# A fused attention, Mamba-2 and cross-attention kernel: the second softmax's exponential moves to the untransposed scores, most constants load behind the first spread, and the slots are renumbered

## The chip, the cores and the metric

The kernel runs on one core of one Trainium2 chip. The metric is device time in microseconds of the whole execution. Five engines have queues of their own and meet only through semaphores: TensorE (PE in the profile; PEld is its weight load), VectorE (DVE), ScalarE (ACT), GpSimd (POOL) and SyncE (SP, which here only issues DMAs). Each engine works its queue in order: an instruction that waits holds up everything behind it on that engine.

## The reference, cut to what matters

There are 32 sequences of 128 tokens with 256 features, all in float32. Three blocks follow each other.

```python
# 1: distance-aware causal self-attention of 16 heads, then a feed-forward layer of 1024
scores = q @ k.T / sqrt(dk)
p0 = softmax(where(allow, scores, NEG)) * allow
dist = sqrt(clip((sum(p0) - cumsum(p0)) * |i - j|, 0))
scores = scores * clip(exp(dist * gamma), 1e-5, 1e5)
x = layer_norm(query + softmax(where(allow, scores, NEG)) @ v @ Wo.T + bo)
x = layer_norm(x + relu(x @ W1.T + b1) @ W2.T + b2)
# 2: a Mamba-2 block (input projection, causal conv of 4 taps, silu, selective scan, gated norm, output)
# 3: cross-attention of 8 heads, without the causal mask
scores = einsum('bqhd,bkhd->bhqk', q, k) / sqrt(dh)
scores = where(pad_mask, -1e9, scores)
p = softmax(scores, axis=-1)
out = h + einsum('bhqk,bkhd->bqhd', p, v) @ Wo
```

The change touches the softmax of block 3, the start of the program, and the order of everything.

## The kernel before, in words

Sequences are worked two at a time, so there are 16 pairs. The work of a pair is cut into some 130 named steps, and each step has a position: `AT[name]`, a slot number between 0 and 255. 64 slots make an iteration; a step at slot 96 is done in slot 32 of the iteration after the one in which its pair began (lag 1). So a full iteration holds self-attention of pair i, the feed-forward layer of pair i-1, the Mamba block of pair i-1 or i-2 and the cross-attention of pair i-3. `run()` writes the queue of one engine: for each slot, for lags 3, 2, 1, 0, and in each lag cross, Mamba, feed-forward, self-attention, every step whose slot it is. A position thus only decides the order on its own engine; when a step starts is left to the semaphores. Steps that come in eight units (two sequences times four groups of four heads) repeat every 6 slots, the four units of cross-attention every 9. Iterations 0 to 3 and the last three are written out, 4 to 15 are a loop; `EDGE` gives other positions for pair 0, pair 14 (-2) and pair 15 (-1).

The steps that the text speaks of, with their engine and line:

- Self-attention, per unit u: `score` (PE L1235, L1242), `max1` (DVE L954), `take` (ACT L669), `exp1` (ACT L675), `scan` (DVE L959), `dist` (POOL L582), `log`, `root`, `eff` (ACT L684, L689, L693), `dec` (DVE L968), `max2` (DVE L974), `less2` (POOL L571), `turn` (PE L1205, a transposition), `exp2` (ACT L698), `av` (PE L1262), `out` (DVE L980).
- Start of a pair: `qp`, `kp`, `vp` project (PE L1172), `q`, `k`, `ql`, `kl` evacuate, and `spread()` on SP writes q and k to DRAM and reads them back in another layout (L478 to L488); unit 0's `score` waits for that.
- Feed-forward: `t_att`, `wo`, `s1` (DVE L994), `rs1` (ACT L646), `cen1` (DVE L925), `t_x1` (PE L1198), `x1b` (POOL L595, L598), `x1_hi`, `x1_lo`, `up0` to `up3`, `relu0` to `relu3`, `down0`, `down1` (PE L1292).
- Mamba: `taps` (DVE L1052, six instructions), `clip` (DVE L1056), `xc` (DVE L1059), `gscan` (DVE L1068), `zev` (ACT L768, L769), `cb` (PE L1351), `cbev` (ACT L798).
- Cross-attention, per unit v: `score3` (PE L1395, L1399), `max3` (DVE L1118: the negated row maximum), `less3` (ACT L822: score minus maximum, an Identity with bias, four instructions of 128 columns), `turn3` (PE L1205), `exp3` (ACT L828: Exp of the transposed scores from PSUM to SBUF), `av3` (PE L1413), `co` (DVE L1126, L1128). All of a unit's PSUM results share one bank, `cross`, so the next `score3` waits for `co` of the unit before. For the last two pairs each unit has a bank of its own.

At the start SP issues the first pair's inputs with the first weights (`LOADS_W`, `LOADS_A`), then three of the 30 transfers in `LOADS` (the two halves of `w1` and `w2`), then the first spread, then the other 27. `ALL_LOADED` is the count that all 30 give; ScalarE waits for it in slot 32 of iteration 0 (L638), VectorE in slot 34, TensorE in slot 46, GpSimd in slot 63. VectorE scales the key weights (L860, L862) before the first projection.

## Time and profile before

| | us |
|---|---|
| median of 3 runs | 1385.44 (1382.78 to 1387.41) |
| the profiled execution's own time | 1388.63 |
| its span | 1386.8 |
| PE busy | 1233.0 (89%) |
| ACT busy | 1153.3 (83%) |
| DVE busy | 1123.8 (81%) |
| POOL busy | 500.3 (36%) |

The span runs from the first to the last instruction. From 268.9 us to 1212.5 us every stretch of 78.5 to 78.8 us holds the same work: that is one full iteration. What lies ahead of it is the filling of the pipeline, what lies behind it the emptying. A busy share is an average over all of that, so it doesn't say which engine sets the time of an iteration; the idle time of each engine inside one iteration, and what ended it, does.

### The profile page before, as it was taken

The numbers are of one execution on the slowest core, as the hardware profiler recorded it, in microseconds if no ns is written. First come the engines' busy times: TensorE is split into PE (matmuls) and PEld (weight loads), VectorE is DVE, ScalarE is ACT, GpSimd is POOL, SyncE is SP. The second block draws the span as 40 slices with busy tenths as digits, with TensorE's granted clock in tenths as the row PEclk, the third lists the DMA queues.
The fourth block names the chain that finished last, engine by engine and source line by source line (L and its number), as shares of the span: only waits on it lengthen the run. The fifth ranks groups of instructions, "written<-read, shape, count | busy, mean of one in ns | idle before, by whom it ended". The sixth has DMA issues, their size and how long they took to land.

```text
span 1386.8 us, 24897 instructions
## 1 busy us (share of the span) xinstructions
PE 1233.0 (89%) x7616; PEld 1063.2 (77%) x7616; DVE 1123.8 (81%) x2185; ACT 1153.3 (83%) x2949; POOL 500.3 (36%) x387
## 2 busy tenths in 40 slices
PE   3678789898989999898989999898999999898876
PEld 2557587787979788787969788787978788787765
DVE  2857797979899897989889797979889797977462
ACT  2768788989898998989899898989899898986453
POOL 4335342434434243443434243343434343340100
PEclk7568899999999999999999999999999999999998
DMA  8130403040311313040310313040220304000010
GB/s 272 58 114 26 127 1 107 32 130 31 119 41 38 108 36 106 30 129 30 103 56 23 106 46 113 30 129 30 86 73 23 106 30 129 30 23 32 16 39 8
DMA packets 49927, 95.91 MB, mean 69 GB/s; under 512 B 5728, under 2 KB 40032, under 8 KB 43488
## 3 DMA queue, kind: packets, MB, share of 16 engines
q1 hardware_dynamic: 47200, 78.53, 18.5%
q10 hardware_dynamic: 2688, 16.91, 3.1%
q8 instruction: 19, 0.31, 0.1%
q14 instruction: 20, 0.16, 0.0%
HBM read 74.32 MB, written 21.10 MB: 69 GB/s over the span
## 4 chain that ended last, share of the span: by engine, by line
PE 57%; DVE 14%; issue 10%; DMA 7%; POOL 6%; ACT 4%; SPq 2%; DVEq 0%; POOLq 0%; ACTq 0%
PE mamba L1172 9%; PE ffn L1292 7%; PE cross L1172 5%; PE ffn L1172 5%; PE attn_out L1262 5%; PE mamba L1338 4%; DMA ks<-k_d 4%; PE scores L1172 3%; PE turned L1205 3%; PE cross L1413 3%; PE cross L1399 3%; POOL dec L571 3%; DVE e L959 2%; DVE acc L1052 2%; DMA k_d<-hT 2%
## 5 line engine op out<-in xcount | busy, mean ns | idle before, releaser
L582 POOL TENSOR_TENSOR dec<-e,distg 128x512 f32<-128x512 f32 x128 | 165.6, 1294 | 383.1 <-DVE e L959 294.1
L571 POOL TENSOR_TENSOR dec<-dec,m 128x512 f32<-128x512 f32 x128 | 143.3, 1119 | 239.1 <-DVE m L974 239.1
L684 ACT ACTIVATE dec<-dec,tiny_c,rz 128x128 f32<-128x128 f32 x512 | 214.7, 525 | 8.1 <-POOL dec L582 6.0
L959 DVE TENSOR_TENSOR_SCAN e<-keep,e 128x516 f32<-128x516 f32 x128 | 165.4, 1292 | 1.5 <-ACT e L675 1.5
L675 ACT ACTIVATE e<-scores,m 128x128 f32<-128x128 f32 x512 | 150.4, 416 | 0.0
L1262 PE MATMUL attn_out<-v,e 128*128 128x102 f32 x1024 | 140.6, 282 | 3.9 <-ACT e L698 3.7
L1052 DVE SCALAR_TENSOR_TENSOR acc<-mamba,convw,acc 128x254 f32<-128x254 f32 (+2 forms) x288 | 115.7, 471 | 32.2 <-ACT acc L749 32.2
L1262 PEld LDWEIGHTS attn_out<-v,e 128*128 128x128 f32 x1024 | 133.5, 200 | 8.3 <-ACT e L698 5.0
L968 DVE SCALAR_TENSOR_TENSOR dec<-dec,sc 128x512 f32<-128x512 f32 x128 | 107.6, 840 | 28.3 <-ACT dec L693 28.0
L1292 PE MATMUL ffn<-w,hT 128*128 128x256 f32 x512 | 115.9, 380 | 0.2 <-DVE hT L1007 0.2
L1205 PE MATMUL turned<-ident,dec 128*128 128x128 f32 x512 | 81.8, 285 | 37.1 <-POOL dec L571 37.0
L669 ACT ACTIVATE sc<-scores 128x512 f32<-128x512 f32 x128 | 78.8, 615 | 33.3 <-DVE m L954 33.3
L1292 PEld LDWEIGHTS ffn<-w,hT 128*128 128x128 f32 x512 | 95.0, 190 | 11.9 <-issue 0.4
L954 DVE TENSOR_REDUCE m<-scores 128x4 f32<-128x512 f32 x128 | 87.1, 680 | 17.3 <-PE scores L1242 16.8
L1205 PEld LDWEIGHTS turned<-ident,dec 128*128 128x128 f32 x512 | 62.6, 149 | 44.7 <-issue 41.8
L1172 PE MATMUL mamba<-xnT,win 128*128 128x256 f32 x384 | 93.5, 388 | 0.7 <-ACT xnT L735 0.7
L1242 PE MATMUL scores<-ks,qs 128*128 128x256 f32 x256 | 78.2, 389 | 16.5 <-DMA ks<-k_d 16.3
L698 ACT ACTIVATE e<-turned 128x512 f32<-128x512 f32 x128 | 77.8, 608 | 17.3 <-PE turned L1205 16.9
L974 DVE TENSOR_REDUCE m<-dec 128x4 f32<-128x512 f32 x128 | 86.8, 678 | 3.4
L689 ACT ACTIVATE dec<-dec 128x512 f32<-128x512 f32 x128 | 83.1, 649 | 1.3
L693 ACT ACTIVATE dec<-dec 128x512 f32<-128x512 f32 x128 | 82.1, 642 | 1.7
L613 POOL TENSOR_TENSOR ez<-zc,ez 128x512 f32<-128x512 f32 x32 | 49.0, 1531 | 95.0 <-ACT ez L775 95.0
(222 smaller groups left out, 3361.9 us busy)
## 6 DMA issues: line engine op xcount, KB each, us to landing
qs<-q_d SPq DMA_DIRECT2D x16, 1024.0 KB, 5.7
ks<-k_d SPq DMA_DIRECT2D x64, 256.0 KB, 5.3
decay_all<-decay_d ACTq DMA_DIRECT2D x16, 1024.0 KB, 4.5
q_d<-hT SPq DMA_DIRECT2D x16, 512.0 KB, 2.8
k_d<-hT SPq DMA_DIRECT2D x16, 512.0 KB, 3.1
xT<-in_xT SPq DMA_DIRECT2D x16, 256.0 KB, 2.6
cT<-in_cR SPq DMA_DIRECT2D x16, 256.0 KB, 2.9
xin<-in_x SPq DMA_DIRECT2D x16, 256.0 KB, 5.8
```

Of the source, the lines that this page charges most:

```text
L571: V.tensor_tensor(out_, in_, m.unsqueeze(2).broadcast_to([P, 4, P]), ALU.subtract).then_inc(done.sem, 1)
L582: V.tensor_tensor(d, e0[:, u % 2, :, 0:P], heads(distg[:, u % 4, :]), ALU.mult).then_inc(distanced.sem, 1)
L675: last = S.activation(e0[:, u % 2, n_, 1:P + 1], scores[u % 2][:, n_ * P:(n_ + 1) * P], ACT.Exp, bias=m1[:, u % 2, n_:n_ + 1])
L684: last = S.activation(part, part, ACT.Ln, bias=tiny_c[:], scale=rz[:, u % 2, n_:n_ + 1])
L954: V.tensor_reduce(m1[:, u % 2, :], heads(scores[u % 2][:]), AX, ALU.max, negate=True).then_inc(maxed.sem, 1)
L959: V.tensor_tensor_scan(e, keep[:], e, 0.0, ALU.mult, ALU.add).then_inc(cumulated.sem, 1)
L968: V.scalar_tensor_tensor(dec0[:, u % 2, :], dec0[:, u % 2, :], 1e-5, sc0[:, u % 4, :], ALU.max, ALU.mult).then_inc(decayed.sem, 1)
L1052: V.scalar_tensor_tensor(o, x_[:, :, 0:P - back], convw[:, m, k:k + 1], o, ALU.mult, ALU.add).then_inc(tap_done.sem, 1)
L1172: last = M.matmul(out_, w, x_, start=(n_ == 0), stop=(n_ == len(terms) - 1))
L1205: last = M.transpose(bank_[:, n_ * P:(n_ + 1) * P], src[:, n_ * P:(n_ + 1) * P], ident[:])
L1262: last = M.matmul(attn_out[:, at_:at_ + WIDE0 * (DH0 + 1)], e1[:, u % 2, n_ * P:(n_ + 1) * P], v0[:, b, hd:hd + WIDE0, :].rearrange("q n d ...
L1292: last = M.matmul(ffn[:, b * D:(b + 1) * D], hT[:, k, b * P:(b + 1) * P], w2[:, k, :], start=(k == 0), stop=(k == FM - 1))
```

## The change: what it does

1. `less3` on ScalarE is now Exp with the same bias, so the exponential is taken before the transposition. `exp3` is now a `tensor_copy` from PSUM to SBUF on VectorE; ScalarE's `exp3` is gone. Instructions per unit: ScalarE one less, VectorE one more.
2. The key weights and bias are scaled by ScalarE instead of VectorE.
3. All 30 transfers of `LOADS` are issued behind the first spread, and behind a wait until the spread of q has landed.
4. `AT` and `EDGE` have new positions.

The diff, with `AT` whole and `EDGE` cut to a few lines:

```diff
AT = {
-    "qp": 0, "q": 0, "kp": 1, "k": 3, "vp": 30, "v": 35, "score": 15, "max1": 16, "take": 19, "exp1": 20, "scan": 23,
-    "recip": 25, "dist": 7, "log": 28, "root": 29, "eff": 30, "dec": 31, "max2": 32, "less2": 15, "turn": 36,
-    "exp2": 37, "av": 41, "out0": 60, "out1": 83, "t_att": 88, "attT": 90, "wo": 96, "xb": 69, "s1": 94, "rs1": 96,
-    "cen1": 96, "x1b": 80, "t_x1": 98, "x1_hi": 99, "x1_lo": 100, "up0": 106, "relu0": 105, "up1": 107, "relu1": 107,
-    "up2": 111, "relu2": 112, "up3": 117, "relu3": 115, "down0": 118, "down1": 125, "s2": 127, "rs2": 129,
-    "cen2": 129, "x2": 112, "sq": 132, "xn": 134, "t_xn": 136, "xnT": 136, "resid": 142, "xbc0": 138, "conv0": 142,
-    "taps0": 140, "xbc1": 144, "conv1": 146, "taps1": 146, "xbc2": 148, "conv2": 152, "taps2": 155, "dt": 150,
-    "dt_raw": 154, "dt_pos": 154, "dt_abs": 156, "dt_exp": 157, "dt_log": 157, "sp": 157, "decay": 158,
-    "decay_store": 160, "decay_load": 164, "esig0": 143, "clip0": 144, "lnsig0": 147, "sigm0": 148, "xc0": 167,
-    "esig1": 157, "clip1": 159, "lnsig1": 162, "sigm1": 171, "xc1": 172, "esig2": 159, "clip2": 163, "lnsig2": 170,
-    "sigm2": 173, "xc2": 175, "z0": 161, "zev0": 166, "z1": 165, "zev1": 175, "zclip0": 169, "zclip1": 181,
-    "zlog0": 181, "zsig0": 186, "zlog1": 184, "zsig1": 190, "zs0": 166, "zs1": 173, "cb": 175, "cbev": 179,
-    "gscan0": 166, "gscan1": 169, "gscan2": 177, "gscan3": 182, "mix0": 181, "mix1": 184, "xt0": 178, "xtok0": 182,
-    "xt1": 182, "xtok1": 184, "y0": 186, "yskip0": 185, "ygate0": 187, "y1": 188, "yskip1": 189, "ygate1": 193,
-    "sqy0": 191, "sqy1": 194, "rsg": 197, "yt0": 190, "yT0": 193, "yt1": 194, "yT1": 194, "wout": 200, "h": 200,
-    "k1": 195, "k1ev": 196, "v1": 201, "v1ev": 205, "mom3": 201, "rs3": 201, "cen3": 201, "t_h": 205, "xh3T": 205,
-    "q1": 206, "q1ev": 207, "score3": 210, "max3": 210, "less3": 212, "turn3": 214, "exp3": 213, "av3": 217,
-    "co": 216, "t_co": 246, "coT": 247, "wo1": 250, "res": 249, "ql": 2, "kl": 5,
+    "qp": 0, "q": 0, "kp": 0, "k": 3, "vp": 28, "v": 35, "score": 15, "max1": 16, "take": 19, "exp1": 20, "scan": 23,
+    "recip": 25, "dist": 9, "log": 28, "root": 29, "eff": 30, "dec": 31, "max2": 32, "less2": 16, "turn": 36,
+    "exp2": 37, "av": 41, "out0": 60, "out1": 83, "t_att": 90, "attT": 91, "wo": 96, "xb": 68, "s1": 94, "rs1": 96,
+    "cen1": 96, "x1b": 81, "t_x1": 98, "x1_hi": 100, "x1_lo": 100, "up0": 106, "relu0": 105, "up1": 108, "relu1": 107,
+    "up2": 110, "relu2": 113, "up3": 117, "relu3": 116, "down0": 118, "down1": 125, "s2": 128, "rs2": 129,
+    "cen2": 130, "x2": 114, "sq": 134, "xn": 133, "t_xn": 136, "xnT": 135, "resid": 140, "xbc0": 138, "conv0": 139,
+    "taps0": 139, "xbc1": 145, "conv1": 145, "taps1": 147, "xbc2": 147, "conv2": 151, "taps2": 157, "dt": 151,
+    "dt_raw": 152, "dt_pos": 154, "dt_abs": 155, "dt_exp": 156, "dt_log": 157, "sp": 157, "decay": 159,
+    "decay_store": 159, "decay_load": 163, "esig0": 143, "clip0": 140, "lnsig0": 148, "sigm0": 152, "xc0": 160,
+    "esig1": 154, "clip1": 153, "lnsig1": 158, "sigm1": 170, "xc1": 172, "esig2": 158, "clip2": 166, "lnsig2": 169,
+    "sigm2": 173, "xc2": 177, "z0": 161, "zev0": 169, "z1": 166, "zev1": 176, "zclip0": 169, "zclip1": 181,
+    "zlog0": 185, "zsig0": 185, "zlog1": 187, "zsig1": 188, "zs0": 168, "zs1": 174, "cb": 179, "cbev": 176,
+    "gscan0": 166, "gscan1": 169, "gscan2": 177, "gscan3": 183, "mix0": 182, "mix1": 183, "xt0": 180, "xtok0": 183,
+    "xt1": 181, "xtok1": 184, "y0": 188, "yskip0": 186, "ygate0": 187, "y1": 188, "yskip1": 189, "ygate1": 195,
+    "sqy0": 189, "sqy1": 197, "rsg": 197, "yt0": 191, "yT0": 195, "yt1": 197, "yT1": 197, "wout": 200, "h": 200,
+    "k1": 196, "k1ev": 198, "v1": 202, "v1ev": 203, "mom3": 201, "rs3": 201, "cen3": 202, "t_h": 205, "xh3T": 203,
+    "q1": 207, "q1ev": 207, "score3": 210, "max3": 210, "less3": 212, "turn3": 215, "exp3": 213, "av3": 217,
+    "co": 216, "t_co": 246, "coT": 247, "wo1": 249, "res": 250, "ql": 2, "kl": 4,
...
EDGE = {
    0: {
-        "qp": (3,), "q": (1,), "kp": (5,), "vp": (21,), "v": (36,), "score": (15, 17, 22, 36, 37, 44, 53, 59),
-        "max1": (11, 16, 31, 34, 37, 46, 55, 58), "take": (15, 27, 36, 41, 42, 53, 55, 56),
...
+        "q": (3,), "kp": (3,), "k": (5,), "vp": (5,), "v": (11,), "score": (19, 26, 28, 30, 31, 45, 51, 55),
+        "max1": (19, 21, 30, 34, 40, 50, 56, 58), "take": (23, 24, 37, 39, 45, 47, 55, 61),
+        "exp1": (11, 16, 33, 39, 43, 51, 56, 58), "scan": (26, 28, 36, 40, 50, 53, 59, 64),
...
    -1: {
...
-        "turn3": (230, 231, 242, 247), "exp3": (233, 246, 249, 250), "av3": (235, 247, 248, 250),
...
+        "exp3": (239, 248, 250, 252), "av3": (239, 249, 250, 255), "co": (248, 253, 254, 255), "t_co": (255,),
...
         ]
         W_LOADED, A_LOADED, ALL_LOADED = 16 * len(LOADS_W), 16 * len(LOADS_A), 16 * len(LOADS)
-        EARLY = 3
 
 
         def after(p):
@@ -505,8 +505,6 @@
             load_a(0)
             for dst, src in LOADS_A:
                 eng.dma_start(dst, src).then_inc(loaded_a.sem, 16)
-            for dst, src in LOADS[:EARLY]:
-                eng.dma_start(dst, src).then_inc(loaded.sem, 16)
             eng.wait_ge(set_up.sem, 1)
             for i in range(LAGS + 1):
                 if i:
@@ -514,7 +512,8 @@
                     load_a(i)
                 spread(i)
                 if i == 0:
-                    for dst, src in LOADS[EARLY:]:
+                    eng.wait_ge(q_spread.sem, q_spread.at(0, 16))
+                    for dst, src in LOADS:
                         eng.dma_start(dst, src).then_inc(loaded.sem, 16)
                 if i >= 1:
                     load_x(i - 1, i == 1)
@@ -624,6 +623,11 @@
             S = nc.scalar
             act.preload_act_table_set("natural_log_exp_and_others")
 
+            ROOT = 1.0 / math.sqrt(math.sqrt(DH0))
+            act.wait_ge(loaded_w.sem, W_LOADED)
+            S.activation(flat(wk0), flat(wk0), ACT.Copy, scale=ROOT).then_inc(wk_ready.sem, 1)
+            S.activation(bk0[:], bk0[:], ACT.Copy, scale=ROOT).then_inc(wk_ready.sem, 1)
+
             def set_up_gamma():
                 act.wait_ge(loaded_a.sem, A_LOADED)
                 act.wait_ge(set_up.sem, 1)
@@ -649,6 +653,7 @@
 
             def attention(t, p):
                 if at(t, "q", p):
+                    act.wait_ge(wk_ready.sem, 2)
                     act.wait_ge(q_proj.sem, q_proj.at(p, 1))
                     act.wait_ge(down_done.sem, down_done.at(p - 1, 0))
                     for c in range(KC):
@@ -820,12 +825,8 @@
                     act.wait_ge(maxed3.sem, maxed3.at(p, v + 1))
                     for n_ in range(4):
                         last = S.activation(sc3_(p, v)[:, n_ * P:(n_ + 1) * P], bank3(p, v)[:, n_ * P:(n_ + 1) * P],
-                                            ACT.Identity, bias=m3[:, v % 2, n_:n_ + 1])
+                                            ACT.Exp, bias=m3[:, v % 2, n_:n_ + 1])
                     last.then_inc(less3.sem, 1)
-                v = unit3(t, "exp3", p)
-                if v is not None:
-                    act.wait_ge(turned3.sem, turned3.at(p, v + 1))
-                    S.activation(e3_(p, v), bank3(p, v)[:], ACT.Exp).then_inc(exp3.sem, 1)
                 if at(t, "xh3T", p):
                     act.wait_ge(xh3_turned.sem, xh3_turned.at(p, 1))
                     for c in range(KC):
@@ -855,11 +856,6 @@
         def _(dve):
             V = nc.vector
             n = [4]
-            ROOT = 1.0 / math.sqrt(math.sqrt(DH0))
-            dve.wait_ge(loaded_w.sem, W_LOADED)
-            V.tensor_scalar(wk0[:].rearrange("q c n -> q (c n)"), wk0[:].rearrange("q c n -> q (c n)"), ROOT, None,
-                            ALU.mult).then_inc(wk_ready.sem, 1)
-            V.tensor_scalar(bk0[:], bk0[:], ROOT, None, ALU.mult).then_inc(wk_ready.sem, 1)
 
             def step(ins):
 
@@ -1116,6 +1112,10 @@
                     dve.wait_ge(scored3.sem, scored3.at(p, v + 1))
                     dve.wait_ge(less3.sem, less3.at(p, v - 1))
                     V.tensor_reduce(m3[:, v % 2, :], heads(bank3(p, v)[:]), AX, ALU.max, negate=True).then_inc(maxed3.sem, 1)
+                v = unit3(t, "exp3", p)
+                if v is not None:
+                    dve.wait_ge(turned3.sem, turned3.at(p, v + 1))
+                    V.tensor_copy(e3_(p, v), bank3(p, v)[:]).then_inc(exp3.sem, 1)
                 v = unit3(t, "co", p)
                 if v is not None:
                     b, jj = divmod(v, 2)
```

In a full iteration the new positions change the order of each queue only in places. TensorE: `kp` goes ahead of `av` 4, `k1` ahead of `yt1`, `turn` 7 ahead of `q1`, `xbc2` ahead of `av` 7, `av3` 0 ahead of `t_att`, `wo1` ahead of `score` 7; `cb` goes back behind `turn3` 3 and `xt0` behind `av3` 3. VectorE: `scan` 7 goes ahead of `cen2`, `dec` 7 ahead of `cen3`, `clip1` from behind `s1` to ahead of `max3` 1, `max1` 2 ahead of `taps2`, `xc0` from behind `max2` 1 to ahead of `cen1`, `clip2` from ahead of `v` to behind `dec` 1; the new copies stand ahead of `max1` 1, ahead of `s1`, behind `max2` 1 and behind `scan` 4. ScalarE: `zlog` and `zsig` go back, `cbev` goes ahead of `eff` 3. GpSimd's order is unchanged.

## Rows read from the trace of the kernel before

**Rows 1.** Busy time by stretch: from:to length, busy of PE, PEld, DVE, ACT, POOL, granted clock, DMA.
```profile
583.60:662.20 78.60, 73.99 (x476) 64.29 (x476) 69.28 (x136) 71.42 (x186) 30.47 (x23) 1.00 0.22 70
...
629.50:648.40 18.90, 15.17 (x88) 11.44 (x87) 18.67 (x36) 18.21 (x50) 8.28 (x6) 1.00 0.15 56
648.40:693.20 44.80, 44.76 (x302) 41.35 (x303) 39.26 (x75) 39.60 (x102) 18.71 (x14) 1.00 0.24 78
```

**Rows 2.** Waits of PE, 583.6 to 662.3 us: us in total, times, longest.
```profile
PE cross L1205 <- ACT sc L822: 1.4, 2, 1.1
PE turned L1205 <- POOL dec L571: 1.3, 1, 1.3
PE cross L1395 <- DVE co L1128: 1.0, 2, 0.6
PE ffn L1198 <- DVE s L925: 0.7, 1, 0.7
```

**Rows 3.** One line's instructions: duration ns min/median/max.
```profile
L828 ACT ACTIVATE e<-cross x56: 569/633/682, 232.1 to 1276.6; 128x512 f32<-128x512 f32 x56
...
L1035 DVE COPY resid<-x x16: 415/418/1384, 149.0 to 1321.7; 128x512 f32<-128x512 f32 x16
...
L959 DVE TENSOR_TENSOR_SCAN e<-keep,e x128: 1197/1224/1847, 30.4 to 1229.9; 128x516 f32<-128x516 f32 x128
...
L571 POOL TENSOR_TENSOR dec<-dec,m x128: 1029/1040/1964, 38.5 to 1242.2; 128x512 f32<-128x512 f32 x128
```

**Rows 4.** Timeline, 583.6 to 662.3 us: start us, us, engine, line.
```profile
588.05 0.68 DVE L1088 TENSOR_TENSOR y<-mamba,dskip_r 128x512 f32<-128x512 f32 x1
588.65 0.17 DVE L964 RECIPROCAL rz<-e 128x4 f32<-128x4 f32 x1
...
627.67 0.18 DVE L1126 RECIPROCAL rz<-cross 128x4 f32<-128x4 f32 x1 [0.52 <-PE cross L1413]
```

**Rows 5.** Timeline of the middle of the iteration, from max3 1 to turn 1.
```profile
629.56 0.69 DVE L1118 TENSOR_REDUCE m<-cross 128x4 f32<-128x512 f32 x1 [0.61 <-PE cross L1399]
...
636.32 0.39 DVE L1056 TENSOR_SCALAR esig<-esig 128x512 f32<-128x512 f32 x1
636.63 0.17 DVE L964 RECIPROCAL rz<-e 128x4 f32<-128x4 f32 x1
...
640.54 1.71 DVE L959 TENSOR_TENSOR_SCAN e<-keep,e 128x516 f32<-128x516 f32 x1
...
646.64 0.68 DVE L1059 TENSOR_TENSOR acc<-acc,esig 128x512 f32<-128x512 f32 x1
...
646.80 1.42 POOL L571 TENSOR_TENSOR dec<-dec,m 128x512 f32<-128x512 f32 x1 [2.34 <-DVE m L974]
...
648.36 0.63 PE L1205 MATMUL turned<-ident,dec 128*128 128x128 f32 x4 [1.32 <-POOL dec L571]
```

**Rows 6.** The start: timeline, transfer sizes, and busy time by stretch.
```profile
4.51 1.76 DVE L860 TENSOR_SCALAR wk<-wk 128x512 f32<-128x512 f32 x1 [4.51 <-DMA bk<-in_bk]
...
27.14 0.77 PE L1242 MATMUL scores<-ks,qs 128*128 128x256 f32 x2 [10.13 <-DMA ks<-k_d]
...
39.81 0.20 ACT L639 ACTIVATE nega<-nega 8x1 f32<-8x1 f32 x1 [2.84 <-DMA wo<-in_wo]
...
w<-in_w SPq DMA_DIRECT2D x1, 1024.0 KB
...
zc<-in_w SPq DMA_DIRECT2D x1, 512.0 KB
...
20.00:40.00 20.00, 6.24 (x18) 4.83 (x19) 6.06 (x9) 6.24 (x18) 4.79 (x4) 0.59 1.03 306
40.00:70.00 30.00, 21.44 (x98) 19.91 (x96) 28.57 (x41) 24.19 (x64) 11.45 (x8) 0.56 0.02 5
```

**Rows 7.** Busy time by stretch, the emptying of the pipeline.
```profile
1212.50:1300.00 87.50, 79.84 (x494) 68.59 (x493) 63.64 (x126) 56.11 (x137) 21.51 (x18) 1.00 0.08 28
1300.00:1386.80 86.80, 64.20 (x356) 52.41 (x355) 40.13 (x88) 42.52 (x105) 3.46 (x3) 0.92 0.05 19
```

19 lines of the change are left out of this document (9 added, 10 removed), and 95 rows, old and new, of the table EDGE.

## The prediction

> **What bounds the kernel now.** I read first the busy time by stretch, because the 40 slices and the shares of the whole span mix filling, steady work and emptying. A full iteration takes 78.6 us, and in it TensorE is busy 73.99, ScalarE 71.42, VectorE 69.28 and GpSimd 30.47 [rows 1]. So TensorE sets the time, with 4.6 us of waits; the granted clock is 1.00 there, so none of it is the clock. The second view is the list of TensorE's waits in that iteration [rows 2]: 1.4 for `less3` (twice), 1.3 for `less2`, 1.0 for `co` (twice), 0.7 for `cen1`, and 0.2 for `xh3T`: together the 4.6. The third view is busy time again, cut where these waits lie [rows 1]. From 648.4 to 693.2 TensorE is busy 44.76 of 44.80: whatever is faster elsewhere gains nothing there. From 629.5 to 648.4 it is VectorE that never rests, 18.67 of 18.90. The fourth view, the timeline, says what happens there: it begins with `max3` 1 at 629.56, which waited for TensorE, and ends with `turn` 1 at 648.36, which waited for `less2` 1, which waited for `max2` 1 on VectorE [rows 5]. So an iteration is a chain: 44.8 us of TensorE without a gap, some 15 us of alternation in which TensorE has 0.3 us of waits and then two of 0.6, and 18.8 us bound by VectorE. Since TensorE follows without a gap, each tenth that VectorE takes longer between these two marks is a tenth more per iteration.
>
> **The copy and the exponential.** `less3` stays four instructions of 128 columns; only its function changes (0.0). Dropping `exp3` frees ScalarE by at most its duration, 0.63 per unit, 2.5 per iteration [rows 3]. ScalarE has 7.2 us idle per iteration already, so this is worth nothing by itself. The copy costs VectorE 0.60 per unit: nothing in the trace copies 512 float32 columns out of PSUM, but the sum L1088, which reads 512 out of PSUM, is followed 0.60 later by the next instruction [rows 4]. The other end is 0.42, the copy of 512 columns within SBUF [rows 3]. I take 0.60, the row that reads PSUM. That is 2.4 per iteration, on an engine with 9.3 idle; what counts is where each copy stands.
>
> The Trainium skill bears on it, VectorE: DVE Perf Modes, "Why PSUM operands drop a tier": a copy within SBUF can use both read ports, an operand in PSUM takes a float32 one down to one element per cycle. By that rule the copy costs what L1088 costs and the sum stands; at 0.42 each the forecast would be 2.3 us lower over 13 iterations. No run here shows the copy yet.
>
> Unit 0 is covered: its copy stands ahead of `max1` 1, and VectorE waited 0.52 ahead of `co` 0 [rows 4]; `av3` 0 now goes ahead of `t_att`, which then fills part of TensorE's wait for `co` 0. Behind the waiting copy stand `max1` 1, `scan` 0 and `co` 0; its input, `turn3` 0, is ready when `out1` ends. Net 0.0. Units 2 and 3 stand behind `max2` 1, where TensorE is the one without gaps (0.0). Unit 1 stands in the stretch that VectorE bounds: +0.60. There `s1` and all behind it wait with the copy for `turn3` 1, and TensorE, ScalarE and GpSimd wait for `s1`'s followers.
>
> **The order of VectorE in that stretch.** `xc0` (L1059) comes in from behind it: 646.64 to 647.24 before, +0.60 [rows 5]. `clip1` goes out, to ahead of `max3` 1 where VectorE waits 0.61 anyway: -0.31, the step from 636.32 to 636.63 [rows 5]. So `max2` 0 and all behind it on VectorE and GpSimd is late by 0.60 + 0.60 - 0.31 = 0.89. `clip2` goes from ahead of `scan` 2 to behind `dec` 1. Where it stood it was partly free: `scan` 2 took 1.71 [rows 5] beside GpSimd's `x1b`, against a median of 1.22 [rows 3]: with or without `clip2` it ended when `x1b` let it. Where it stands now it is 0.3 in full. Against that, `less2` 1 took 1.42 with `xc0` beside it, while its median is 1.04 [rows 3, 5]; with a copy out of PSUM there instead I credit 0.38. Sum: 0.89 + 0.33 - 0.38 = 0.84 per iteration, at `turn` 1.
>
> The Trainium skill has a mechanism for that credit: SBUF — State Buffer, "SBUF: two separate sides", says VectorE and GpSimd share one pair of ports under an exclusive lock, which VectorE takes in a 2-port mode or with two SBUF inputs. `xc0` has two, the copy none. If the rule were wrong, the 0.38 would go and the sum be 1.22.
>
> Elsewhere in the iteration the new positions fill waits, and I price them: `turn` 7 ahead of `q1` fills TensorE's 0.2, but `q1` starts when it did; `scan` 7 and `dec` 7 fill VectorE's waits for `rs2` and `rs3`, and `kl` comes some 0.7 earlier, hence the spread; but score 0 comes no earlier than its place on TensorE. 0.0 in all. The bounds for an iteration are +0.3 (a cheap copy, and the placing of `xc0` hidden in the wait for `rs1`) and +1.3 (no credit). Over 13 full iterations I take 13 x 0.84 = +11 (bounds +4 to +17).
>
> **The start.** The scaling took 1.76 on VectorE [rows 6], plus the bias; ScalarE does 512 columns in 0.5 to 0.6, so the projections start 1.2 to 1.6 earlier. The first spread comes earlier by that and by some more, since nothing is queued ahead of it: the first score, at 27.14 before, some 3 us sooner. But ScalarE then runs into slot 32: in the trace it already waited there 2.84 us, until 39.81, for the last constant [rows 6]. Between 20 and 40 us the DMA engines were busy at a share of 1.03 and moved 306 GB/s [rows 6]. Now the 2048 KB of `w1` and `w2` (512, 512 and 1024), which went through while nothing else did, join that queue: 2.10 MB / 306 GB/s = 6.9 us, less about 1 since the spread is out sooner, so the constants are complete near 45.5 instead of 39.8. The new wait on SP holds up behind it these 30 transfers and the second pair's inputs; only the former are urgent. From 40 to 70 us VectorE is busy 28.57 of 30 [rows 6], so the delay is not made up by waiting less; `v` is out of that stretch (-0.6) and the new `EDGE` for pair 0 may win one more. I take +3.5 (bounds 0 and +6).
>
> **The end.** In the last two stretches TensorE is idle 7.7 and 22.6 us [rows 7], all of it a single pair's chain. `exp3` on VectorE lets ScalarE run its four `less3` back to back (-0.5). The rest is a new order that I can't price unit by unit: I take -1 in all, bounds -8 (a quarter of the idle time) and +5.
>
> **Sum.** 11 + 3.5 - 1 = +13.5. The profiled execution would go from 1388.6 to 1402.1; it was 3.2 above the median of the runs, so the median goes from 1385.4 to 1398.9, say 1399. Own range, 1388 to 1410.
>
> **The rivals.** *A, the waits of TensorE are filled.* If VectorE's stretch isn't as tight as I read it, the fills count: the 0.2 ahead of `q1`, `t_att` behind `av3` 0, the earlier spread, ScalarE's 2.5 less. Of 4.6 us of waits some 0.9 go: 13 x -0.9 = -11.7, start +2, end -1: 1375. For it: each of these waits is in the rows. Against it: `max3` 1 to `turn` 1 has no rest into which two more instructions fit. *B, no net effect.* The copy and `xc0` fit into the latency between the moments and `cen1` (ScalarE's `rs1` lies between), the steady iteration stays; start +3, end -3: 1385. *C, ScalarE is caught too.* `cbev` now precedes `eff` 3 while `cb` comes later on TensorE; if ScalarE stands there 1.2 us and `relu2` is late for `up3`, an iteration is 2.0 longer: 26 + 4 = 1415. It decides once `cb` ends later than `zev` 1, which by the rows it does not quite.
>
> **Chances.** Forecast 0.50, A 0.27, B 0.14, C 0.09. A measurement of this kernel tells about 0.3% from no change, that is 4.2 us. Faster is A, 0.27; same is B, 0.14; slower is the forecast and C, 0.59. The range for eight in ten reaches down to A's time and up to near C's: 1375 to 1411.
>
> **What would show it.** A full iteration of 79.4 us instead of 78.6; VectorE without rest from `max3` 1 to `max2` 1, and TensorE's wait at `turn` 1 above 1.3 (near 2); `less2` 1 near 1.04; the copy at 0.65 to 0.70 in duration; the projections at 5.5 us, ScalarE waiting in slot 32 until 45 us. I am wrong if an iteration is 78.6 or less, or if ScalarE passes slot 32 before 41 us.

## The result, and the profile after

The median goes from 1384.2 us (4 runs, 1382.78 to 1387.41) to 1399.12 (4 runs, 1398.06 to 1399.93): ratio 1.0095, 95% interval 1.008 to 1.0109 (the two medians by themselves divide to 1.0108). The change is slower, by 13 to 15 us, and its median is the 1399 that was forecast. The profiled executions differ by less, 1388.63 against 1398.51, because the one of before lay above its median: 9.9 us, where +13.5 was forecast for them.

Where the 9.9 us between the two spans lie, cut at the first `down0` of a full iteration and at the one that begins the emptying (L1292 at 268.88 and 1212.50 before, at 270.13 and 1226.23 after):

| part | before | after | difference | forecast |
|---|---|---|---|---|
| to the first mark | 268.88 | 270.13 | +1.2 | +3.5 |
| 12 iterations (the forecast counted 13) | 943.62 | 956.10 | +12.5 (1.04 each) | 0.84 each |
| behind the second mark | 174.30 | 170.47 | -3.8 | -1 |

The busy time by stretch, after, answering to [rows 1]: from:to length, busy of PE, PEld, DVE, ACT, POOL, granted clock, DMA. The second line runs from `max3` 1 to `turn` 1.

```profile
589.15:668.85 79.70, 73.92 (x477) 64.11 (x475) 72.11 (x140) 70.39 (x182) 28.59 (x23) 1.00 0.22 69
635.70:655.10 19.40, 15.06 (x87) 11.34 (x85) 19.23 (x38) 17.40 (x49) 7.71 (x6) 1.00 0.15 54
655.10:699.90 44.80, 44.67 (x301) 41.05 (x302) 41.36 (x76) 39.05 (x101) 17.71 (x15) 1.00 0.23 76
```

VectorE's stretch has grown from 18.80 to 19.38 us and is as full as it was; the 44.8 us of TensorE behind it are the same. That is +0.58, and an iteration is 1.04 longer. The list of TensorE's waits in one iteration, after, against [rows 2], has the rest:

```profile
PE cross L1205 <- ACT sc L827: 1.7, 2, 0.9
PE turned L1205 <- POOL dec L570: 1.3, 1, 1.3
PE ffn L1198 <- DVE s L921: 1.0, 1, 1.0
PE cross L1395 <- DVE co L1128: 0.9, 2, 0.6
PE scores L1242 <- DMA ks<-k_d: 0.7, 1, 0.7
```

The wait for `less3` grew by 0.3, the one for `cen1` by 0.3, and the last line is new: TensorE stands 0.7 at the first score for the spread of k. `xh3T` (0.2) is gone. Sum: +1.0 to +1.1. A wait that is gone need not give back its whole length, as e1_kl shows below.

The stretch, timeline after, against [rows 5]: start us, us, engine, line.

```profile
635.71 0.67 DVE L1114 TENSOR_REDUCE m<-cross 128x4 f32<-128x512 f32 x1
...
640.71 0.65 DVE L1118 COPY e<-cross 128x512 f32<-128x512 f32 x1
641.29 0.67 DVE L990 TENSOR_TENSOR s<-ffn,xin 128x512 f32<-128x512 f32 x1
...
643.66 0.68 DVE L1055 TENSOR_TENSOR acc<-acc,esig 128x512 f32<-128x512 f32 x1
...
644.90 0.68 DVE L970 TENSOR_REDUCE m<-dec 128x4 f32<-128x512 f32 x1
...
647.11 1.91 DVE L955 TENSOR_TENSOR_SCAN e<-keep,e 128x516 f32<-128x516 f32 x1
...
653.17 0.65 DVE L970 TENSOR_REDUCE m<-dec 128x4 f32<-128x512 f32 x1
653.90 1.04 POOL L570 TENSOR_TENSOR dec<-dec,m 128x512 f32<-128x512 f32 x1 [2.67 <-DVE m L970]
655.09 0.63 PE L1205 MATMUL turned<-ident,dec 128*128 128x128 f32 x4 [1.27 <-POOL dec L570]
```

Read it in differences from `max3` 1. `s1` comes 0.53 later than before (5.58 against 5.05): the copy ahead of it, 0.58 from its start to the next. From `s1` to `max2` 0 are 3.61 us against 3.33: `xc0` in, `clip1` out. From there to `max2` 1 are 8.27 against 8.13: `clip2` adds 0.14. From `max2` 1 to `turn` 1 are 1.92 against 2.29, since `less2` 1 takes 1.04 without `xc0` beside it. Together +0.58.

Where the new wait comes from, VectorE's, GpSimd's and SP's instructions after, ahead of the spread:

```profile
608.09 0.87 DVE L932 SCALAR_TENSOR_TENSOR hT<-scores,bk,hT 128x256 fp32r<-128x256 f32 x2
608.25 1.28 POOL L602 TENSOR_TENSOR x<-s,ln2w_r 128x512 f32<-128x512 f32 x1 [2.48 <-DVE s L921]
608.88 1.20 DVE L1092 TENSOR_TENSOR y<-y,ez 128x512 f32<-128x512 f32 x1
608.99 0.37 SPq L478 DMA_DIRECT2D q_d<-hT  x1
609.61 1.60 POOL L605 TENSOR_TENSOR x<-x,ln2b_r 128x512 f32<-128x512 f32 x1
610.09 1.67 DVE L964 SCALAR_TENSOR_TENSOR dec<-dec,sc 128x512 f32<-128x512 f32 x1
611.89 0.69 DVE L970 TENSOR_REDUCE m<-dec 128x4 f32<-128x512 f32 x1
612.49 0.86 DVE L938 SCALAR_TENSOR_TENSOR hT<-scores,bk,hT 128x256 fp32r<-128x256 f32 x2
613.39 0.36 SPq L480 DMA_DIRECT2D k_d<-hT  x1
```

and in the kernel before `ygate1` (L1096), `x2` on GpSimd (L603), `ql` (L936), `dec` 6 and `kl` (L942):

```profile
600.61 0.69 DVE L1096 TENSOR_TENSOR y<-y,ez 128x512 f32<-128x512 f32 x1 [0.35 <-issue]
602.97 2.14 POOL L603 TENSOR_TENSOR x<-s,ln2w_r 128x512 f32<-128x512 f32 x1 [3.03 <-DVE s L925]
603.95 0.85 DVE L936 SCALAR_TENSOR_TENSOR hT<-scores,bk,hT 128x256 fp32r<-128x256 f32 x2
604.81 0.85 DVE L968 SCALAR_TENSOR_TENSOR dec<-dec,sc 128x512 f32<-128x512 f32 x1
606.39 0.87 DVE L942 SCALAR_TENSOR_TENSOR hT<-scores,bk,hT 128x256 fp32r<-128x256 f32 x2
```

In both orders `scan` 7 stands ahead of `ql`. What is new between `ql` and `kl` is `ygate1`: it stood ahead of `cen2` and now stands behind `ql`, a move that the list of moves in "The change: what it does" leaves out. `ql` (608.09) comes 1.5 us sooner against the `turn` 1 of the iteration before. From `ql` to `kl` (612.49) are then 4.40 us instead of 2.44: 1.1 for `ygate1`, and 0.8 since `dec` 6 takes 1.67 instead of 0.85. So `kl` is 0.4 later. `dec` 6 ran beside GpSimd before too. The difference is how much of GpSimd's instruction was left when it began: 0.30 us before (until 605.11), 1.12 now (until 611.21). Both times `dec` 6 ended 0.55 behind that end; the last section counts this over all units. `ks` can't go before `k_d` is out; so q is early for nothing and k is late.

The start, after, against [rows 6]:

```profile
4.51 0.63 ACT L628 ACTIVATE wk<-wk 128x512 f32<-128x512 f32 x1 [2.48 <-DMA bk<-in_bk]
...
25.07 0.77 PE L1242 MATMUL scores<-ks,qs 128*128 128x256 f32 x2 [10.56 <-DMA ks<-k_d]
...
44.03 0.20 ACT L643 ACTIVATE nega<-nega 8x1 f32<-8x1 f32 x1 [9.53 <-DMA wo<-in_wo]
```

The first score is 2.1 sooner, and ScalarE passes the last constant 4.2 later. At the first mark 1.2 of it are left.

### The profile page after: what moved, and what is told of

It is laid out like the page before. It is cut to its first block, busy times and chain, and to the rows that moved or that the text cites. A ratio compares the mean times of both kernels' runs of the same rounds, so it can differ in the third digit from the quotient of the medians.

```text
span 1396.7 us, 24899 instructions
## 1 busy us (share of the span) xinstructions
PE 1224.2 (88%) x7616; PEld 1054.0 (75%) x7616; DVE 1168.5 (84%) x2247; ACT 1132.0 (81%) x2887; POOL 473.2 (34%) x387
## 4 chain that ended last, share of the span: by engine, by line
PE 42%; DVE 22%; issue 13%; DMA 9%; ACT 5%; POOL 5%; SPq 3%; DVEq 0%; POOLq 0%; ACTq 0%
PE ffn L1292 7%; DMA ks<-k_d 5%; PE ffn L1172 5%; PE mamba L1172 4%; PE mamba L1338 4%; PE attn_out L1262 3%; PE cross L1172 3%; DVE acc L1048 3%; DVE e L955 3%; DMA k_d<-hT 3%; PE turned L1205 3%; POOL dec L570 2%; PE scores L1172 2%; PE cross L1399 2%; DVE dec L964 2%
## 5 line engine op out<-in xcount | busy, mean ns | idle before, releaser
L581 POOL TENSOR_TENSOR dec<-e,distg 128x512 f32<-128x512 f32 x128 | 159.6, 1247 | 378.9 <-DVE e L955 299.1
L570 POOL TENSOR_TENSOR dec<-dec,m 128x512 f32<-128x512 f32 x128 | 135.0, 1055 | 283.0 <-DVE m L970 283.0
L1262 PE MATMUL attn_out<-v,e 128*128 128x102 f32 x1024 | 137.3, 279 | 2.8 <-ACT e L703 2.8
L964 DVE SCALAR_TENSOR_TENSOR dec<-dec,sc 128x512 f32<-128x512 f32 x128 | 112.5, 879 | 19.1 <-ACT dec L698 19.0
L1292 PE MATMUL ffn<-w,hT 128*128 128x256 f32 x512 | 116.5, 381 | 0.4 <-DVE hT L1003 0.4
L1292 PEld LDWEIGHTS ffn<-w,hT 128*128 128x128 f32 x512 | 94.8, 190 | 12.4 <-issue 0.5
L1242 PEld LDWEIGHTS scores<-ks,qs 128*128 128x128 f32 x256 | 50.3, 202 | 46.8 <-issue 26.2
L694 ACT ACTIVATE dec<-dec 128x512 f32<-128x512 f32 x128 | 80.9, 632 | 1.2
```

The lines of the kernel that those rows point to most:

```text
L570: V.tensor_tensor(out_, in_, m.unsqueeze(2).broadcast_to([P, 4, P]), ALU.subtract).then_inc(done.sem, 1)
L581: V.tensor_tensor(d, e0[:, u % 2, :, 0:P], heads(distg[:, u % 4, :]), ALU.mult).then_inc(distanced.sem, 1)
L964: V.scalar_tensor_tensor(dec0[:, u % 2, :], dec0[:, u % 2, :], 1e-5, sc0[:, u % 4, :], ALU.max, ALU.mult).then_inc(decayed.sem, 1)
L1242: last = M.matmul(scores[u % 2][:].rearrange("q (c n k) -> q c n k", c=KC, n=2)[:, :, n_, :], qs[:, 2 * j + n_, b * P:(b + 1) * P].bitcast ...
L1262: last = M.matmul(attn_out[:, at_:at_ + WIDE0 * (DH0 + 1)], e1[:, u % 2, n_ * P:(n_ + 1) * P], v0[:, b, hd:hd + WIDE0, :].rearrange("q n d ...
L1292: last = M.matmul(ffn[:, b * D:(b + 1) * D], hT[:, k, b * P:(b + 1) * P], w2[:, k, :], start=(k == 0), stop=(k == FM - 1))
```

## The experiments

Periods are means over 11 iterations (`max3` of unit 0, from the second pair's to the thirteenth's), "stretch" is the median from `max3` 1 to `turn` 1, ratios are to the kernel before. All figures but the ratio are from the profiled execution.

| run | us per iteration | stretch | ratio (95% interval) |
|---|---|---|---|
| before | 78.64 | 18.80 | 1 |
| after | 79.67 | 19.38 | 1.0095 (1.008 to 1.0109) |
| e1_kl | 79.30 | 19.39 | 1.0035 (1.0018 to 1.0051) |
| e3_loads | 79.94 | | 1.0053 (1.0038 to 1.0069) |
| e4_only_exp | 79.90 | 19.01 | 1.0188 (1.0173 to 1.0202) |
| e5_exp_act | 80.33 | 20.03 | 1.0218 (1.0197 to 1.0239) |
| e6_both | 83.24 | | 1.0457 (1.0438 to 1.0475) |
| e7_xc0 | 79.94 | 18.83 | 1.0122 (1.0106 to 1.0138) |
| e8_scale | 78.71 | | 1.0002 (0.9992 to 1.0011) |
| e9_xc0_late | 79.90 | 18.83 | 1.0071 (1.0057 to 1.0085) |
| e10_copy_late | 80.30 | 19.18 | 1.0141 (1.0123 to 1.016) |
| e11_clip2 | 80.16 | 19.06 | 1.0126 (1.0107 to 1.0145) |
| e12_before_fill | 78.82 | | 1.0112 (1.0089 to 1.0135) |
| e13_kl_loads_clip2 | 79.20 | | 1.0003 (0.9991 to 1.0015) |

**e1_kl**, against the changed kernel:

```
-"ql": 2, "kl": 4,
+"ql": 2, "kl": 3,
```

> The changed kernel with one position moved: `kl` goes from behind `max2` 6 to ahead of it on VectorE. In the changed kernel an iteration is 79.7 us (before 78.6), and its trace has a wait that the one before had not: TensorE stands 0.7 us at the first score for the spread of k (`ks`), because `kl` starts at 613.3, 0.4 later against `turn` 1 than before, behind `ygate1` (1.20 us) and `dec` 6 (1.67 us). Theory (the late spread is half of the loss): `kl` and all four `ks` transfers come 0.6 earlier, the wait falls to about 0.1, an iteration goes to 79.1 to 79.3, and the time falls by 5 to 7 us to some 1393, ratio to the kernel before about 1.005. Rival (the spread only takes the place of another limit, VectorE's stretch alone sets the iteration): the wait for `ks` shrinks, another wait of TensorE grows by as much, the iteration stays at 79.6 to 79.7 and the ratio at 1.009.

79.30 us per iteration; the wait for `ks` is gone from the list, and the other four stand as they did (1.7, 1.3, 1.0, 0.9). The theory holds: the late spread was 0.37 of the 1.04 per iteration, which is 4.4 us over 12, and the profiled execution is 4.3 shorter. `dec` 6 still takes 1.68; `kl` only no longer stands behind `max2` 6. The wait itself averaged 0.74 over the 11 iterations and only 0.37 came back: the changed kernel's iterations run from 79.40 with a wait of 0.45 to 80.06 with 1.13, so by these numbers the first 0.35 of it costs nothing and the rest costs its full length. The ratios differ by more, 0.6%; they are of two comparisons, each uncertain by 0.15%.

**e3_loads**, against the changed kernel:

```
+            for dst, src in LOADS[:3]:
+                eng.dma_start(dst, src).then_inc(loaded.sem, 16)
             eng.wait_ge(set_up.sem, 1)
...
-                    eng.wait_ge(q_spread.sem, q_spread.at(0, 16))
-                    for dst, src in LOADS:
+                    for dst, src in LOADS[3:]:
```

> The changed kernel with the constants' order of before: the first three (2048 KB) again ahead of the first spread, the rest behind it, and no wait for the first q spread. Scaling stays on ScalarE. Theory (the start as predicted, of which the trace shows ScalarE at the last constant until 44.0 us instead of 39.8, but only +1.2 us at the first full iteration): ScalarE passes the last constant near 40 us, the first score is 1 to 2 us later than 25.1, and the time falls by 1 to 3.5 us; iteration unchanged at 79.7; ratio 1.007 to 1.009. Rival (the delay at the constants is made up before the third pair enters, the start is worth nothing): first full iteration at the same time within 0.5 us, ratio 1.0095.

Faster, by more than the theory said. ScalarE passes the last constant at 40.33 instead of 44.03, though the first score is at 28.03, 3.0 later than after. The first `down0` is at 117.3 instead of 122.1 us, and `max3` of the first pair at 224.1 instead of 229.1. So the constants bind and the first score doesn't. The ratio falls by 0.4%. Its iteration in the profiled execution is 79.94 although its steady order is that of the changed kernel. The list of waits, at 600 to 680 and at 1000 to 1080 us, says where that comes from:

```profile
PE scores L1243 <- DMA ks<-k_d: 0.8, 1, 0.8
...
PE scores L1243 <- DMA ks<-k_d: 1.4, 1, 1.4
```

The wait for `ks` averages 1.00 against 0.74 in the changed kernel, and its iterations run from 79.57 with a wait of 0.64 to 80.56 with 1.61. So the late spread makes the iteration depend on when the transfer lands; with `kl` put back, e1_kl's eleven iterations lie between 79.28 and 79.33. Why the transfers landed later in this execution isn't shown.

**e4_only_exp**, against the kernel before: the exchange alone.

```
-                                            ACT.Identity, bias=m3[:, v % 2, n_:n_ + 1])
+                                            ACT.Exp, bias=m3[:, v % 2, n_:n_ + 1])
...
-                    S.activation(e3_(p, v), bank3(p, v)[:], ACT.Exp).then_inc(exp3.sem, 1)
...
+                    V.tensor_copy(e3_(p, v), bank3(p, v)[:]).then_inc(exp3.sem, 1)
```

> The kernel before with only the exchange of the exponential: ScalarE takes Exp in the four narrow instructions, VectorE copies the turned result; all positions, loads and scaling as before. Theory: the copy of unit 1 stands in the stretch that VectorE bounds, +0.6 us there; the other three copies are hidden; an iteration is 79.2 (78.64 before), and 13 iterations give +7 to +8, ratio 1.0055; the credit on the GpSimd instruction is not had, since `xc0` stays beside it. Rival A (the copy is hidden in latencies of the alternation, the positions alone cost): 78.6 to 78.8 and ratio 1.000 to 1.002. Rival B (the old positions do not suit the copy, further waits come in): over 79.5, ratio over 1.009.

26 us slower, almost twice the whole change: rival B. An iteration is 1.26 longer, although the stretch grew by 0.2 only. The copy of unit 1 costs its 0.54 there, but the credit that the theory denied is had: the copy of unit 2 now stands between `max2` 1 and `xc0`, and `less2` 1 beside it takes 1.04 instead of 1.42. TensorE's waits in one iteration:

```profile
PE cross L1395 <- DVE co L1128: 2.1, 3, 1.1
PE ffn L1198 <- DVE s L921: 1.3, 1, 1.3
PE cross L1205 <- ACT sc L822: 1.3, 2, 1.1
```

The wait for `co` comes three times now, not twice. The third is behind the stretch: between `max2` 1 and `co` 2 VectorE has the copy of unit 2 and `xc0`, and TensorE stands 1.09 us at 655.43. The copy of unit 2 isn't hidden in the old order. The other loss is the emptying: from `max3` of the fourteenth pair to the end it takes 149.8 us, against 137.6 before and 133.6 after. The new order of the last pairs is worth 16 us, but only against this.

**e5_exp_act**, against the changed kernel: the exponential back on ScalarE (the reverse of the edit above), and of the position tables:

```
-        "s2": (129,), "cen2": (131,), "xn": (134,), "xnT": (136,), "resid": (149,), "xbc0": (139,), "conv0": (140,),
+        "cen2": (131,), "sq": (134,), "resid": (164,), "xbc0": (140,), "conv0": (141,), "taps0": (144,),
...
-        "out1": (82,), "t_att": (89,), "attT": (92,), "wo": (93,), "xb": (77,), "rs1": (97,), "cen1": (95,),
+        "out1": (89,), "t_att": (91,), "attT": (92,), "wo": (92,), "s1": (95,), "rs1": (95,), "cen1": (97,),
...
```

> The changed kernel with the exponential of the cross softmax back on ScalarE behind the turn, and, since the new order of the last two pairs is written for the copy, the positions of these two pairs from the kernel before. The steady positions stay as changed. Theory (VectorE's stretch pays for the copy of unit 1, 0.58 us before `s1` in the changed kernel's trace; the other copies are hidden): an iteration goes from 79.67 to 79.1, the wait for `ks` stays at 0.7; the old emptying is 4 us longer than the new one; start unchanged; together 1399 - 7 + 4 = 1396, ratio 1.007. Rival (the copies of units 2 and 0 cost as well, which the run with the exchange alone suggests: its iteration rose by 1.26 and not by 0.6, with a new wait of 1.1 at `co` 2): an iteration of 78.6 to 78.8, ratio 1.001 to 1.003.

Neither. An iteration is 80.33, longer than with the copy, and the stretch 20.03. TensorE's waits:

```profile
PE cross L1206 <- ACT sc L828: 2.5, 2, 1.6
PE turned L1206 <- POOL dec L571: 1.5, 2, 1.3
```

and ScalarE there:

```profile
643.68 1.09 ACT L828 ACTIVATE sc<-cross,m 128x128 f32<-128x128 f32 x4
644.68 0.40 ACT L769 ACTIVATE dta<-dta 8x256 f32<-8x256 f32 x1
644.99 0.61 ACT L695 ACTIVATE dec<-dec 128x512 f32<-128x512 f32 x1
645.52 0.60 ACT L834 ACTIVATE e<-cross 128x512 f32<-128x512 f32 x1
646.02 0.62 ACT L763 ACTIVATE esig<-esig 128x512 f32<-128x512 f32 x1
```

ScalarE doesn't rest there, and `less3` comes late (1.6 where it was 0.8). The new order moved `esig1` and `lnsig1` ahead by three and four slots, into the room that the exponential left. Order and exchange belong together; undoing one alone is not its price. With the new positions of the last two pairs kept as well (e2_exp_act), the engines would wait for each other in a ring, so there is no time for it.

**e6_both**, against e5_exp_act:

```
-"xc0": 160, "clip1": 153, "clip2": 166, "kl": 4
+"xc0": 167, "clip1": 159, "clip2": 163, "kl": 3
```

and the loads as in e3_loads.

> As the run before this one (exponential on ScalarE, old positions of the last two pairs), and also: `xc0`, `clip1` and `clip2` at their places of before, `kl` ahead of `max2` 6, and the first three constants ahead of the first spread without the wait. What is left of the change is the scaling on ScalarE, the new order of the first pairs and the other steady positions (`turn` 7 ahead of `q1`, `scan` 7 and `dec` 7 in VectorE's waits). Theory: VectorE's stretch is the one of before (18.8 us), the wait for `ks` is gone, and the fills are worth 0 to 0.4: an iteration of 78.2 to 78.6; the start is 4 us sooner than in the kernel before, the end the same: ratio 0.994 to 0.997, faster than both. Rival (the other new positions cost by themselves): an iteration of 78.9 or more, ratio 1.000 or above.

83.24 us per iteration, far from both. My edit was at fault: `clip1` went back behind `s1`, while `lnsig1`, which reads its result, stayed at its new place on ScalarE:

```profile
661.27 0.39 DVE L1058 TENSOR_SCALAR esig<-esig 128x512 f32<-128x512 f32 x1
661.69 0.63 ACT L764 ACTIVATE esig<-esig 128x512 f32<-128x512 f32 x1 [3.31 <-DVE esig L1058]
```

Behind this waiting instruction ScalarE has `rs1`, on it hangs `cen1`, and TensorE stood 3.6 us. The run says nothing of the rest.

**e7_xc0**, against the changed kernel:

```
-"xc0": 160,
+"xc0": 167,
```

> The changed kernel with `xc0` alone back at its place behind `max2` 1. Theory (its move makes room for the copy of unit 2; with the exchange alone, `xc0` and this copy stood between `max2` 1 and `co` 2 and TensorE waited 1.1 there): `max2` 0 comes 0.6 earlier, `turn` 1 by 0.2 to 0.6, but a wait near 1.0 at `co` 2 appears; an iteration is 79.8 to 80.1, ratio 1.011 to 1.015. Rival (the terms as predicted, +0.60 for `xc0` in the stretch against 0.38 of credit, nothing behind it): an iteration of 79.45, ratio 1.007.

The theory: the stretch falls to 18.83, `cen1`'s wait to 0.4, and a third wait for `co` appears, 1.08 us at 658.54.

```profile
PE cross L1395 <- DVE co L1128: 2.0, 3, 1.1
```

`less2` 1 still takes 1.04, since the copy of unit 2 stands ahead of `xc0`: it is this copy that earns the credit, not the move of `xc0`. Net an iteration is 0.27 longer, with the same wait for `ks` (0.73 on average). With the copy there, moving `xc0` ahead is a gain.

**e8_scale**, against the kernel before: the two scalings moved from VectorE to ScalarE.

```
+            S.activation(flat(wk0), flat(wk0), ACT.Copy, scale=ROOT).then_inc(wk_ready.sem, 1)
+            S.activation(bk0[:], bk0[:], ACT.Copy, scale=ROOT).then_inc(wk_ready.sem, 1)
...
-            V.tensor_scalar(wk0[:].rearrange("q c n -> q (c n)"), wk0[:].rearrange("q c n -> q (c n)"), ROOT, None,
-                            ALU.mult).then_inc(wk_ready.sem, 1)
-            V.tensor_scalar(bk0[:], bk0[:], ROOT, None, ALU.mult).then_inc(wk_ready.sem, 1)
```

> The kernel before with only the scaling of `wk` and `bk` on ScalarE; loads, exponential and positions as before. Theory: the first projection starts near 5.3 us instead of 6.98, the first score up to 1.6 earlier, the last constant is seen at the same time (39.8), and the time falls by 0 to 1.6 us: ratio 0.999 to 1.000. Rival (the first score, and what follows, hangs on the projections and not on the constants): the full 1.6 and more arrive at the first full iteration, ratio 0.998. An iteration is 78.6 in both.

The projections start at 5.23 instead of 6.98, the first score at 27.83 (27.14 before), where up to 1.6 earlier was expected. With the first three constants in the queue ahead of the spread, an earlier projection gains nothing: ratio 1.0002.

**e9_xc0_late**, against the changed kernel: `kl` as in e1_kl, loads as in e3_loads, and

```
-"xc0": 160,
+"xc0": 170,
```

> The changed kernel with `kl` ahead of `max2` 6, the first three constants ahead of the first spread without the wait, and `xc0` moved later than in either kernel: behind `co` 2 on VectorE (its reader, `cb`, comes nine slots later). Theory (in the changed kernel `xc0` costs 0.6 of VectorE's stretch, at its old place it costs a wait at `co` 2; behind `co` 2 it costs neither): of the 79.30 of the run with `kl` alone 0.3 to 0.6 go, an iteration is 78.7 to 79.0; the start is 4 to 5 us sooner than in the changed kernel; ratio 0.996 to 1.000. Rival (ScalarE sets the stretch too, as the runs with the exponential put back on it suggest, so `sc` and `rs1` stay where they are): the iteration stays at 79.2 to 79.3, ratio 1.000 to 1.003.

Neither; it is longer than both said. The stretch does fall to 18.83 and `cen1`'s wait to 0.4; but two waits come in farther on, 0.55 for `relu1` and 0.45 at `turn` 2, where the changed kernel had none. An iteration is 0.60 longer than in e1_kl.

**e10_copy_late**, against e9_xc0_late:

```
                 v = unit3(t, "exp3", p)
+                if t in (222, 224) and own("exp3", p) is None:
+                    v = 1 if t == 224 else None
```

> As the run with `xc0` behind `co` 2, and the copy of unit 1 moved from ahead of `s1` to behind `dec` 0, where VectorE would otherwise wait for `rs1`. Theory (the copy ahead of `s1` delays `cen1`, the last of TensorE's four waits there that grew; in the latency of ScalarE's `rs1` it is free): `s1` and all behind it come 0.6 earlier against `max3` 1, the wait at `cen1` falls from 1.0 to 0.5 or less, an iteration is 78.2 to 78.6, ratio 0.990 to 0.996, faster than both kernels. Rival (`av3` 1 and `co` 1 are now the late ones, as TensorE waits 0.6 at `co` 1 already): the wait moves to `cross` and the iteration gains 0.1 or nothing against the run before, ratio as that one's.

The rival's mechanism, at a higher price than it named: TensorE now stands 1.0 for the copy itself ahead of `av3` 1.

```profile
643.94 1.14 PE L1416 MATMUL cross<-v,e 128*128 128x99 f32 x8 [1.00 <-DVE e L1121]
```

An iteration is 0.4 longer than in e9_xc0_late; `s1` and `av3` 1 both hang on VectorE here, and whichever comes second is waited for.

**e11_clip2**, against e10_copy_late:

```
-"clip2": 166,
+"clip2": 163,
```

> As the run with the copy of unit 1 behind `dec` 0, and `clip2` back at its place of before, ahead of `scan` 2. Theory (ahead of `scan` 2 it is free, since `scan` 2 lasts 1.7 to 1.9 us beside GpSimd's `x1b` either way; behind `dec` 1 it costs its 0.3 in VectorE's stretch): `max2` 1 and `turn` 1 come 0.15 to 0.3 earlier, an iteration is shorter by 0.1 to 0.3 and the time by 1 to 4 us against that run. Rival (as measured between the two kernels, where the stretch grew by 0.14 and not 0.33 behind `max2` 0): below 0.1 per iteration, no difference that can be measured.

An iteration is 0.14 shorter (80.16 against 80.30), the stretch 0.12: what the comparison of the two kernels had shown for it, and less than half of what I had priced. The intervals of the ratios overlap.

**e12_before_fill**, against e8_scale: the position table of the first pair from the changed kernel.

```
     0: {
-        "qp": (3,), "q": (1,), "kp": (5,), "vp": (21,), "v": (36,), "score": (15, 17, 22, 36, 37, 44, 53, 59),
+        "q": (3,), "kp": (3,), "k": (5,), "vp": (5,), "v": (11,), "score": (19, 26, 28, 30, 31, 45, 51, 55),
...
```

> The kernel before with the changed kernel's order for the first pair and its scaling on ScalarE; loads, exponential, steady order and last pairs as before. Theory (with the old order of the loads, the new order of the first pair ends the first `down0` near 117.5 us instead of 121.1, as in the runs with the loads restored; nothing of it depends on the copy): an iteration stays at 78.6, the time falls by 2 to 4 us, ratio 0.997 to 0.9985, the one part of the change that is worth having. Rival (the new order of the first pair presupposes the copy, as the steady order does): first full iteration at the same time or later, ratio 1.000 or above.

The rival. The first `down0` is at 119.56 (121.06 before), but from `down1` of the second pair to `down0` of the third are 84.0 us instead of 68.8. There, where the first pair comes to its cross softmax, the wait for `less3`, 0.3 us before, has become:

```profile
PE cross L1208 <- ACT sc L830: 6.1, 3, 4.4
```

The order of the first pair, too, is written for the copy. The iteration is 78.82, near the 78.6 expected.

**e13_kl_loads_clip2**, against the changed kernel: loads as in e3_loads, and

```
-"clip2": 166, "kl": 4
+"clip2": 163, "kl": 3
```

> The changed kernel with the three repairs that each gained something: `kl` ahead of `max2` 6 (79.67 to 79.30 per iteration), the first three constants ahead of the first spread without the wait (4 to 5 us at the start), `clip2` ahead of `scan` 2 (0.14 per iteration). Theory (they add up, since they lie at different places of the period): an iteration of 79.15 to 79.2, start near 224 us at `max3` of the first pair, ratio 0.999 to 1.002, level with the kernel before. Rival (of `kl` and `clip2` one hides the other, since TensorE waits in series): an iteration of 79.3, ratio 1.002 to 1.004.

The theory: 79.20 us per iteration, median 1388.53 against 1388.51, ratio 1.0003 (0.9991 to 1.0015). TensorE's waits are 1.9, 1.0, 0.9 and 0.9. Three small edits make good the whole loss, at an iteration that is still 0.56 longer: the shorter emptying and start pay for it. No version here beats the kernel before.

## Why the prediction was right, by its steps

**The iteration** was forecast at 79.4 and is 79.7. The mechanism, VectorE's stretch between `max3` 1 and `turn` 1, is shown: VectorE is busy 19.23 of 19.40 us in it, and `clip2`, taken out of its new place, gives 0.12 in the stretch and 0.14 in the iteration (e11_clip2), 0.15 and 0.10 in e13_kl_loads_clip2 against e1_kl. Out of the stretch isn't out of the iteration, though: `xc0` behind it gives 0.55 in the stretch and costs more farther on (e7_xc0, e9_xc0_late). Its terms, forecast and measured: copy of unit 1 0.60 and 0.53; `xc0` less `clip1` 0.29 and 0.28; `clip2` 0.33 and 0.14; `less2` 1 -0.38 and -0.37. The sum was 0.84 and is 0.58. The term that was mis-sized most is `clip2`. Its step was right in that `scan` 2 ends when `x1b` lets it, 1.08 to 1.09 behind the end of `x1b`'s first half in every kernel here (medians). It took that end as fixed; but `clip2` in its old place had held `x1b` up, which takes 1.46 beside it and 1.28 without, so `scan` 2 now ends 0.19 earlier and only 0.14 is left of the 0.33. e11_clip2 gives 0.14 for it again.

**What the sum left out** is 0.4 to 0.5 per iteration outside the stretch. The step that failed reads "`kl` comes some 0.7 earlier, hence the spread; but score 0 comes no earlier than its place on TensorE. 0.0 in all". `kl` came 0.4 later: I had overlooked that `ygate1` moves in ahead of it, and how long `dec` 6 would then wait for GpSimd. e1_kl gives the price, 0.37. So 1.03 per iteration came of two terms where I had one, and the forecast was near it partly by luck, because `clip2` was too dear. That the median met the 1399 is luck beyond that: between the profiled executions the sum was 13.5 and is 9.9.

**Units 0, 2 and 3 at nothing** holds in the changed kernel, where none of TensorE's waits at them grew (`co` 0 is 0.57 and was 0.60, `less3` 2 is 0.89 and was 1.08). It is not a property of the copy: in the old order unit 2 costs a wait of 1.1 (e4_only_exp), and it is `xc0`'s move that makes room (e7_xc0). I had `xc0` as a plain cost of 0.60; beside the copy its old place is dearer. The total was right because both were counted against the same kernel before, and the reason "TensorE is the one without gaps" was not enough.

**The copy's duration**, taken as 0.60 start to start, is 0.58, and 0.677 by the median of 56; the forecast said 0.65 to 0.70. The rule of the Trainium skill (VectorE: DVE Perf Modes, "Why PSUM operands drop a tier") agrees with it: the 0.42 of a copy within SBUF was not to be had out of PSUM.

```profile
L1118 DVE COPY e<-cross x56: 652/677/692, 232.7 to 1292.3; 128x512 f32<-128x512 f32 x56
```

**The credit for `less2` 1** is there: 1.04 where it was 1.42. It takes 1.42 in the four kernels in which `xc0` follows `max2` 1 (before, e6_both, e8_scale, e12_before_fill) and 1.04 in the other ten. The rule of the Trainium skill that stood beside it (SBUF — State Buffer, "SBUF: two separate sides") agrees, and also bears on what I missed: `dec` 6 reads two operands in SBUF and ended 0.55 behind the GpSimd instruction that had begun ahead of it.

**TensorE's wait at `turn` 1** was to exceed 1.3 and be near 2. It is 1.27. The 0.58 of the stretch appear at `less3` and `cen1` ahead of it instead: TensorE depends on VectorE several times in the stretch (the forecast's list also counted a second wait of 0.6 in the alternation ahead of it; by the trace TensorE has one there, at `co` 0, and the other 0.61 is VectorE's at `max3` 1), and what it has waited at the first it doesn't wait at the last.

**The start**: forecast +3.5, measured +1.2. Its largest piece was right. With the new loads the constants end at 44.03 (forecast 45.5), and over the kernels with the new order the first `down0` is at 121.1 to 122.1 with the new loads and at 117.3 to 119.6 with the old ones, so the loads cost some 3 us by the means. The scaling's 1.2 to 1.6 were worth nothing by themselves (e8_scale). What probably made up for it is the new order of the first pair, which I had put at 0 to 1: with the old loads its first `down0` comes some 2 us ahead of the 118.9 to 121.6 of the old order. That is a mean over single executions which differ by as much among themselves, so it isn't shown. "The delay is not made up" was wrong at the later marks: +2.3 at the second pair's first score, +1.6 at the third's, +0.5 at `max3` of the first.

**The end**: forecast -1, measured -3.8, within its bounds. Unforeseen is what it is made of: +12 for the exchange in the old order, -16 for the new one (e4_only_exp).

**The rivals.** A needed an iteration of 77.7; no wait of the old list but the 0.2 of `xh3T` went. C did not occur: there is no wait for `cb` in the list. B's idea, that copy and `xc0` fit into the latency of `rs1`, is refuted by the stretch.

What stays open: whether `ygate1` alone or the longer `dec` 6 alone would have made `kl` late, why `ks` landed later in the profiled execution of e3_loads, and how much of the ratio between e1_kl and the changed kernel is the difference of two comparisons.
